# An LSTM over four segment lengths: one interleaved order of its steps, and the low half of each state on VectorE

**Profiler page.** One profiled execution on the slowest core, in us unless ns is written; L12 is line 12 of the kernel. 1 busy time (PEld: TensorE's weight loads), 2 busy tenths in 40 slices (PEclk: granted clock), 3 DMA queues, 4 the chain that ended last, 5 costly groups with the idle time before them and its releaser, 6 DMA issues. The chain is left out here.

```text
span 513.2 us, 7673 instructions
## 1 busy us (share of the span) xinstructions
PE 461.2 (90%) x2418; PEld 386.3 (75%) x2418; DVE 382.2 (74%) x721; ACT 309.3 (60%) x446; POOL 194.6 (38%) x151
## 2 busy tenths in 40 slices
PE   6999996998799799899999899999279999988992
PEld 5999995766578587678889588887158888977992
DVE  2777776578638648858767548888799999678886
ACT  4667655777645544745345633355867886634897
POOL 3444565255634334243132366444032322123430
PEclk9999999999899899999999999999579999989998
DMA  6612210000000000000000000000122210000223
GB/s 197 196 60 61 51 52 1 1 1 0 0 1 0 0 0 0 0 1 0 2 1 1 0 1 0 1 0 0 42 61 63 63 61 1 0 1 1 86 102 140
DMA packets 8520, 16.06 MB, mean 31 GB/s; under 512 B 1456, under 2 KB 1840, under 8 KB 8240
## 3 DMA queue, kind: packets, MB, share of 16 engines
q1 hardware_dynamic: 8496, 15.75, 9.7%
HBM read 11.56 MB, written 4.19 MB: 31 GB/s over the span
## 5 line engine op out<-in xcount | busy, mean ns | idle before, releaser
L568 ACT ACTIVATE gate<-ps,bias_gate 128x1024 f32<-128x1024 f32 (+1 forms) x115 | 118.4, 1083 | 48.8 <-PE ps L1014 45.9
L847 DVE TENSOR_TENSOR gate<-gate,tanh_c 128x1024 f32<-128x1024 f32 (+1 forms) x31 | 44.6, 1438 | 65.1 <-ACT tanh_c L591 64.4
L1014 PE MATMUL ps<-hT_hi,wl_hi 128*128 128x512 f32 (+2 forms) x230 | 75.2, 409 | 14.6 <-ACT gate L568 11.6
L591 ACT ACTIVATE tanh_c<-cell 128x1024 f32<-128x1024 f32 (+1 forms) x32 | 32.9, 1029 | 75.3 <-DVE cell L843 60.5
L464 POOL TENSOR_TENSOR h_rec_lo<-gate,h_rec_hi 128x1024 fp32r<-128x1024 f32 (+1 forms) x16 | 44.6, 2785 | 83.6 <-DVE h_rec_hi L850 83.6
L468 POOL TENSOR_TENSOR hT_lo<-gate,hT_hi 128x512 f32 (+2 forms) x30 | 48.0, 1622 | 74.2 <-DVE hT_hi L853 74.2
L1014 PE MATMUL ps<-hT_hi,wl_lo 128*128 128x512 f32 (+2 forms) x230 | 73.6, 402 | 0.0
L1014 PE MATMUL ps<-hT_lo,wl_hi 128*128 128x512 f32 (+2 forms) x230 | 69.5, 402 | 0.6 <-POOL hT_lo L468 0.6
L1014 PEld LDWEIGHTS ps<-hT_hi,wl_hi 128*128 128x128 f32 x230 | 42.0, 191 | 30.2 <-ACT gate L568 10.9
L1014 PEld LDWEIGHTS ps<-hT_lo,wl_hi 128*128 128x128 f32 x230 | 43.7, 193 | 12.3 <-POOL hT_lo L468 1.3
L1014 PEld LDWEIGHTS ps<-hT_hi,wl_lo 128*128 128x128 f32 x230 | 44.0, 193 | 10.9
(11 more groups left out here) (162 smaller groups left out, 993.0 us busy)
## 6 DMA issues: line engine op xcount, KB each, us to landing
xs<-in_x SPq DMA_DIRECT2D x32, 256.0 KB, 2.6
out<-res SPq DMA_DIRECT2D x14, 256.0 KB, 2.0
wl_raw<-in_WihT SPq DMA_DIRECT2D x1, 1024.0 KB, 5.0
wl_raw<-in_WhhT SPq DMA_DIRECT2D x1, 1024.0 KB, 5.3
out<-res_last SPq DMA_DIRECT2D x2, 256.0 KB, 2.0
adjT_raw<-in_adjT SPq DMA_DIRECT2D x1, 256.0 KB, 2.8
adj_raw<-in_adj SPq DMA_DIRECT2D x1, 256.0 KB, 2.8
layers_raw<-in_layers SPq DMA_DIRECT2D x1, 192.5 KB, 3.9
```

What stands on the lines that cost most here:

```text
L568: nc.scalar.activation(flat(gate[g][par], nw), ps[:, 2 * g:2 * g + 2, 0:nw * HB], GATE_FUNC[g], bias=bias_gate[:, p - 1, r:r + 1]).then_in ...
L591: nc.scalar.activation(flat(tanh_c[par], st["nw"]), flat(cell[cell_slot(st, par)], st["nw"]), ACT.Tanh).then_inc(tanh_ready, 1)
L847: nc.vector.tensor_tensor(go, go, flat(tanh_c[par], nw), ALU.mult).then_inc(h_ready, 1)
L1014: return nc.tensor.matmul(out_, lhsT, rhs, start=start, stop=stop, skip_group_check=True)
```

**Timings so far.**

| | before |
|---|---|
| time, median of 3 (lowest to highest) | 515.69 us (515.24 to 516.47) |
| span of the profiled execution | 513.2 us |
| TensorE matmuls busy | 461.2 us, 90% |
| VectorE busy | 382.2 us, 74% |
| ScalarE busy | 309.3 us, 60% |
| GpSimd busy | 194.6 us, 38% |

**Task.**

```python
h = relu(einsum('ts,bsh->bth', adj, x @ Wg0 + bg0))
h = relu(einsum('ts,bsh->bth', adj, h @ Wg1 + bg1))            # 32 batches, T = 256, 128 features
for p in range(1, 5):                                          # segment length
    nw = T // p
    wins = h[:, :nw * p, :].reshape(B * nw, p, 128)
    last = lstm_last(Wih[p-1], Whh[p-1], bih[p-1], bhh[p-1], wins)   # p steps, state starts at zero
    h = h.at[:, arange(nw) * p + p - 1, :].set(last)           # the next p reads the changed h
x = layernorm(x + h)
x = layernorm(x + edge_attention(x, adj, src, dst))

def lstm_step(h, c, x_t):
    i, f, g, o = split(x_t @ Wih.T + h @ Whh.T + bias)
    c = sigmoid(f) * c + sigmoid(i) * tanh(g)
    return sigmoid(o) * tanh(c), c
```

**Modification.** The steps get a written order, in which jobs of different segment lengths alternate. All loops over steps become straight code. The low half of a new state is computed by VectorE, after the high half; GpSimd keeps only the sums of high and low for p = 4, each of which now waits for a later step's input gate. The cell of a p = 1 step is kept in the buffer of gate G. The tables of the edges move to other steps (from step 16 on to steps 1, 8, 13, 16 and 18).

```diff
+ORDER = ((1, 0, 0), (1, 1, 0), (1, 2, 0), (1, 3, 0), (2, 0, 0), (1, 4, 0), (2, 0, 1), (2, 1, 0), (1, 5, 0), (2, 1, 1),
+         (2, 2, 0), (1, 6, 0), (2, 2, 1), (3, 0, 0), (1, 7, 0), (3, 0, 1), (2, 3, 0), (3, 0, 2), (3, 1, 0), (2, 3, 1),
+         (3, 1, 1), (3, 2, 0), (3, 1, 2), (3, 2, 1), (4, 0, 0), (3, 2, 2), (4, 0, 1), (4, 1, 0), (4, 0, 2), (4, 1, 1),
+         (4, 0, 3), (4, 1, 2), (4, 1, 3))
...
-    ENDS_STEP = N1 + 2 * N2
-    ROWS_STEP = ENDS_STEP + 2
+    ENDS_STEP, ROWS_STEP = 1, 8
+    GATHER_STEP, SCATTER_STEP, LIN_STEP = 13, 16, 18
...
     GpSimd
-            pool.wait_ge(h_high, n + 1)
...
-                last = nc.gpsimd.tensor_tensor(flat(h_rec_lo[slot], nw), o, flat(h_rec_hi[slot], nw).bitcast(F32), ALU.subtract)
...
-                    last = nc.gpsimd.tensor_tensor(los[h], o[:, h, :].rearrange("f (w b) -> f w b", b=HB),
-                                                   his[h].bitcast(F32), ALU.subtract)
-            last.then_inc(h_split, 1)
+        for n, st in enumerate(STEPS):
+            if st["p"] == SK and not st["final"]:
+                pool.wait_ge(gate_ps[GATE_I], n + 2)
                 nc.gpsimd.tensor_tensor(whole, hi.bitcast(F32), lo.bitcast(F32), ALU.add).then_inc(sum_ready, 1)
...
     ScalarE
-                ge(act, h_split if g == GATE_O else c_ready, n - 1)
+                if g == GATE_O and n > 1:
+                    ge(act, h_split, STEPS[n - 2]["kept"])
+                    if STEPS[n - 2]["final"]:
+                        act.wait_ge(last_h, 1)
+                elif g != GATE_O:
+                    ge(act, c_ready, n - 1)
...
+                if g == GATE_I and n > 0 and s == 0:
+                    tanh_cell(n - 1)
+            if not starts_at(n + 1):
+                tanh_cell(n)
...
     VectorE
+        def low_state(n):
+            st = STEPS[n]
+            go = of_step(n)[3]
+            dve.wait_ge(h_high, st["kept"])
+            if parts_of(n) is None:
+                hi, lo = (flat(t[st["slot"]], st["nw"]) for t in (h_rec_hi, h_rec_lo))
+                last = nc.vector.tensor_tensor(lo, go, hi.bitcast(F32), ALU.subtract)
+            else:
+                for h, (hi, lo) in enumerate(zip(*parts_of(n))):
+                    last = nc.vector.tensor_tensor(lo, go[:, h, :].rearrange("f (w b) -> f w b", b=HB), hi.bitcast(F32), ALU.subtract)
+            last.then_inc(h_split, 1)
+
+        for n in range(NS):
+            if n == 0:
+                new_cell(0)
+                continue
+            if STEPS[n - 1]["final"]:
+                last_states(n - 1)
+                new_cell(n)
+                continue
+            new_state(n - 1)
+            if starts_at(n - 1) and starts_at(n):
+                new_cell(n)
+                low_state(n - 1)
+            else:
+                low_state(n - 1)
+                new_cell(n)
+            set_up(n)
+        last_states(NS - 1)
```

More of the change, by code:

```diff
@@ L26 @@
 GATE_FUNC = {GATE_I: ACT.Sigmoid, GATE_G: ACT.Tanh, GATE_F: ACT.Sigmoid, GATE_O: ACT.Sigmoid}
+ORDER = ((1, 0, 0), (1, 1, 0), (1, 2, 0), (1, 3, 0), (2, 0, 0), (1, 4, 0), (2, 0, 1), (2, 1, 0), (1, 5, 0), (2, 1, 1),
[3 rows of a table added]
+SLOT = {(2, 0): 0, (2, 1): 1, (2, 2): 2, (2, 3): 1, (3, 0): 0, (3, 1): 2, (3, 2): 0, (4, 0): 1, (4, 1): 2}
 def lstm_steps(T, skips, job_windows):
-    steps = []
+    starts = {}
     for p in range(1, skips + 1):
-        jobs, w = [], 0
-        for n in job_windows[p]:
-            jobs.append((w, n))
+        w = 0
+        for job, n in enumerate(job_windows[p]):
+            starts[p, job] = (w, n)
             w += n
         assert w == T // p
[L40 to L46, removed]
-    for n, st in enumerate(steps):
[L48 to L57, removed]
+    assert sorted(ORDER) == sorted((p, j, s) for p, j in starts for s in range(p))
+    steps, full, kept = [], 0, 0
+    for p, job, s in ORDER:
+        w0, nw = starts[p, job]
+        final = p == skips and s == p - 1
+        kept += not final
+        steps.append(dict(p=p, job=job, s=s, w0=w0, nw=nw, slot=SLOT.get((p, job)), t0=w0 * p, t1=(w0 + nw) * p,
+                          full=full, final=final, kept=kept))
+        full += s > 0
+    for n, st in enumerate(steps):
+        below = [m for m, o in enumerate(steps) if o["s"] == o["p"] - 1 and o["p"] < st["p"] and o["t0"] < st["t1"] and st["t0"] < o["t1"]]
+        assert all(m < n for m in below)
+        st["need_x"] = steps[max(below)]["kept"] if below else 0
+        own = [m for m, o in enumerate(steps) if (o["p"], o["job"], o["s"] + 1) == (st["p"], st["job"], st["s"])]
+        assert all(m < n for m in own)
+        st["need_h"] = steps[own[0]]["kept"] if own else 0
     return steps
@@ L82, in build @@
     NS = len(STEPS)
-    N1 = len(JW[1])
-    N2 = len(JW[2])
     stacks = {k: ExitStack() for k in ("all", "states", "whole", "weights", "first", "lstm", "edges", "graph", "rows")}
@@ L293, in flat, with starts_at, cell_of @@
         return t[:, :, 0:nw * HB]
[L295 to L318, removed]
+    def starts_at(n):
+        return n < NS and STEPS[n]["s"] == 0
+    def cell_of(st, par):
+        return gate[GATE_G][par] if st["p"] == 1 else cell[st["slot"]]
     SCORES_AT = NK
@@ L333, in build @@
     SOFT_ATTN = [n + ET for n in SOFT_WEIGHT]
-    ENDS_STEP = N1 + 2 * N2
-    ROWS_STEP = ENDS_STEP + 2
-    assert all(STEPS[n]["s"] == 0 for n in range(ENDS_STEP, ROWS_STEP + 1))
+    ENDS_STEP, ROWS_STEP = 1, 8
+    assert all(STEPS[n]["s"] == 0 for n in range(ENDS_STEP + 3)) and all(STEPS[n]["s"] == 0 for n in (ROWS_STEP - 1, ROWS_STEP))
+    ENDS_FULL = next(n for n in range(NS) if STEPS[n]["s"] > 0)
+    assert ENDS_FULL > ENDS_STEP + 2 and ROWS_STEP > ENDS_FULL and STEPS[ROWS_STEP + 1]["s"] > 0
+    GATHER_STEP, SCATTER_STEP, LIN_STEP = 13, 16, 18
     assert T % SK == 0
-    LAST_STEPS = NS - len(JW[SK])
-    assert all((st["p"], st["s"]) == (SK, SK - 1) for st in STEPS[LAST_STEPS:])
+    FINALS = [n for n in range(NS) if STEPS[n]["final"]]
+    assert len(FINALS) == 2 and FINALS[-1] == NS - 1
     SUMS = len(JW[SK]) * (SK - 1)
@@ L453, in _ @@
         assert keys[0] == KEYS
[L455 to L459, removed]
-            pool.wait_ge(h_high, n + 1)
-            o = flat(gate[GATE_O][par], nw)
-            if s < p - 1:
-                last = nc.gpsimd.tensor_tensor(flat(h_rec_lo[slot], nw), o, flat(h_rec_hi[slot], nw).bitcast(F32), ALU.subtract)
-            else:
-                his, los = halves(windows(hT_hi, p), w0, nw, s), halves(windows(hT_lo, p), w0, nw, s)
-                for h in range(2):
-                    last = nc.gpsimd.tensor_tensor(los[h], o[:, h, :].rearrange("f (w b) -> f w b", b=HB),
-                                                   his[h].bitcast(F32), ALU.subtract)
-            last.then_inc(h_split, 1)
-            if p == SK:
-                whole, hi, lo = (windows(t, p)[:, w0:w0 + nw, s, :] for t in (h_whole, hT_hi, hT_lo))
+        for n, st in enumerate(STEPS):
+            if st["p"] == SK and not st["final"]:
+                pool.wait_ge(gate_ps[GATE_I], n + 2)
+                whole, hi, lo = (windows(t, SK)[:, st["w0"]:st["w0"] + st["nw"], st["s"], :] for t in (h_whole, hT_hi, hT_lo))
                 nc.gpsimd.tensor_tensor(whole, hi.bitcast(F32), lo.bitcast(F32), ALU.add).then_inc(sum_ready, 1)
-        lstm_loop(pool, h_low)
         def graph(i, par):
@@ L553, in _, with tanh_cell @@
         stages(act, NK, 4, 6, first)
-        def gates(n, st, par, w0=None):
-            p, s, nw, slot, f = st["p"], st["s"], st["nw"], st["slot"], st["full"]
+        def tanh_cell(m):
+            st, par = STEPS[m], m % 2
+            if m == NS - 1:
+                for h in range(2):
+                    act.wait_ge(c_ready, m + 1 + h)
+                    nc.scalar.activation(flat(tanh_c[par], st["nw"])[:, h], flat(cell_of(st, par), st["nw"])[:, h],
+                                         ACT.Tanh).then_inc(tanh_ready, 1)
+                return
+            act.wait_ge(c_ready, m + 1)
+            nc.scalar.activation(flat(tanh_c[par], st["nw"]), flat(cell_of(st, par), st["nw"]), ACT.Tanh).then_inc(tanh_ready, 1)
+        act.wait_ge(bias_ready, 1)
+        for n, st in enumerate(STEPS):
+            p, s, nw, par = st["p"], st["s"], st["nw"], n % 2
             for g in range(4):
@@ L559, in gates @@
                     continue
-                act.wait_ge(gate_ps[g], (f if g == GATE_F else n) + 1)
-                ge(act, h_split if g == GATE_O else c_ready, n - 1)
-                if g == GATE_O and isinstance(n, int) and n < 2:
+                act.wait_ge(gate_ps[g], (st["full"] if g == GATE_F else n) + 1)
+                if g == GATE_O and n > 1:
[4 more added lines that the diff above has]
+                    ge(act, c_ready, n - 1)
+                if g == GATE_O and n < 2:
                     act.wait_ge(graph_dve, GRAPH_ORDER)
@@ L756, in _ @@
         assert count[0] == GRAPH_ORDER
-        def set_up_first(n):
```

(122 more changed lines are left out.)

**Predicted.** TensorE was taken to set the LSTM stage's pace, idling for gates: 17.3 us that could go, less about 6, leaves 11.3 us of gain. Forecast 504.5 us, range 497 to 511 us.

**Effect.** The kernel now needs 1.0% less time.

The changed kernel takes 510.26 us (509.40 to 511.13) against 515.47 us on the same chip: ratio 0.9896, 95% interval 0.9873 to 0.992. A second measurement gave 509.60 us against 516.20 us, 0.9873 (0.9856 to 0.9889). The gain of 5.2 us (6.6 us the second time) is real, and less than half of what was forecast.

The account below looks back on a forecast made before the run.

Parts of the forecast that it names:

- What could go: LSTM stage: TensorE idle of 13.2 and 0.9 us, clock losses of 2.2 us, about 1 us not shown; 17.3 us in all.
- What is given back: Taken off the 17.3 us: about 6 us, for edge tables at the front and a segment's last two steps.
- tables at the front: Front of the LSTM: short steps still in a row now carry the edge tables' VectorE work, about 3 us lost.
- the last two steps: End of one segment: its last two steps now follow each other directly, about 3 us, two or three VectorE passes.
- Four short steps in a row at the front: Front of the LSTM: four short steps still in a row carry the edge tables' VectorE work, about 3 us.
- Most short steps have a long one beside them: LSTM step order: short steps are mixed with long ones, so most have a long one beside them; no separate size.
- The rival for the slow side: VectorE's low half ahead of the next cell stalls TensorE 1.5 us at 16 recurrent steps: 529 us; slower 0.07.
- The engine: LSTM loop: GpSimd leaves; ScalarE's O gate stops waiting for its low half; VectorE wins back about 0.9 us a step.
- The clock: LSTM stage, stretches where TensorE idles: granted clock losses of 2.2 us were counted among what could go.

**Why the prediction was right in direction and wrong in size.**

The forecast was 504.5 us with 497 to 511 us; the kernel took 510.3 us, inside the range and on the side forecast, with less than half of the 11.3 us gain. The main cause of the gain is the order of the steps: with all of the change but the low halves, which stayed on GpSimd, the kernel took 505.85 us against 515.41 us. The main cause of the shortfall is where VectorE's new and moved work stands in its order. With nothing changed but the place of the edge tables it took 502.55 us, and with the cell put ahead of the low half 504.95 us; about 2.2 us of each difference is a clock fall that the profiles of these two kernels do not show. The two edits were not run together. A short step, below, is the first step of a job, which has no product with the state.

- **What could go.** The forecast counted 17.3 us of idle and lost clock before. The waits before bear this out: 11.6 us for gates, 2.2 us for states, and (0.34 + 0.10 + 0.24) x 5 = 3.4 us of clock, 17.2 us. The sum is right, with some luck: 1.1 of the 13.2 us of idle that it counts up to 360 us lie behind the last LSTM matmul, and 0.9 us of idle from 110 to 115 us is left out.
- **What is given back** was set at 6 us, and this is the step that failed. Left or new after the change are 6.7 us of waits for gates, 3.1 us for a table, and (0.43 + 0.32 + 0.02) x 5 = 3.9 us of clock, 13.7 us in all. The two charges that the forecast made, for tables at the front and for the last two steps, came to about 3.5 us. What it had put at nothing came to about 10 us: 3.1 us for a second table, 3.0 us for the low half ahead of the cell, 2.2 us for a clock fall at the front, and 1.9 us for small waits. By the two sums, 17.2 and 13.7 us, the stage gains 3.5 us; it measured 4.8 us, the rest in gaps that no wait names.
  - "Four short steps in a row at the front" was a miscount. There are six, and three pairs of short steps later. "Most short steps have a long one beside them" does hold, for 12 of 17, but that did not suffice: the stalls of 1.46 and 1.55 us stand at two of the pairs. The six are no burden by themselves: with the tables earlier two of them ran 4.38 us apart, and TensorE did not idle from 95 to 115 us.
  - The first tables (of the edges' ends), charged with about 3 us, cost 1.8 us of stall at 111 to 113 us and, in the first profile, a clock fall behind it (0.68 from 115 to 120 us, 1.6 us). About right, half of it by the clock, which the charge did not speak of; in a second profile of the same kernel the fall stands behind the second table's wait instead (0.73 from 150 to 155 us).
  - The second table (of the adjacency's entries) was left out of the sum. TensorE's forget gate waits for it while VectorE makes it between a low half and a new state: 3.1 us. Made one step earlier, where VectorE else waited 1.1 us, its 2 us of passes cost TensorE no wait.
  - The last two steps, charged with 3 us, cost 0.11 us of idle, and TensorE's gap to the next stage even got 1.3 us shorter (5.1 instead of 6.4 us).
- **The rival for the slow side**, the low half ahead of the cell, was the right mechanism at the wrong size. It was priced at 1.5 us at each of 16 recurrent steps. It costs 1.46 and 1.55 us, but only where two short steps follow a long one; of TensorE's other waits for gates, all but the 1.8 us at the first tables are 0.8 us or shorter. With the cell first those stalls were 0.17 and 0.22 us.
- **The engine.** The forecast had ScalarE's O gate, and so TensorE, wait for GpSimd's low half, and took its removal for a gain: two pieces of 1.67 us become two of 0.69 us, and VectorE's product falls from 2.14 to 1.23 us. Both sizes are right; the path is not. Before, ScalarE waited for a low half 0.5 us at most and 2.7 us in all, and the loop of the short steps, 5.5 us, ran through VectorE's product, the rounding of the high half, the next cell and its tanh, with GpSimd in it only by slowing the product. The Trainium skill, "SBUF — State Buffer", section "Who interferes with whom", says that a VectorE instruction with two SBUF inputs contends with a GpSimd instruction that reads SBUF; the trace agrees, 2,143 ns beside GpSimd and 1,226 ns without (the cell's product, which starts ahead of GpSimd's pass, keeps its 1,217 ns). But with only the low halves moved, in the old order, the kernel took 512.92 us, a gain of 2.5 us, and its short steps came 5.8 us apart instead of 5.5, since the low half (1.29 us) now stood in that loop. In the new order it was worth nothing measurable: with the tables out of the way 502.55 us on VectorE and 502.37 us on GpSimd.
- **The clock** was expected to come back with the idle. It did not: besides the fall behind a stall, 2.2 us went to a fall at the start of the LSTM, seen in both profiles of the changed kernel and in none of its variants. That it belongs to the change is not shown, nor that the executions without a trace had it: four of them had a higher mean clock (0.971 or 0.972 against 0.962 and 0.965) and took at most 1.6 us less.
- **Behind the LSTM** the profiled execution lost 1.75 us more. The granted clock was 0.89 there in a stretch of 10 us that had 1.00 before, which could be 1.1 us of it; this was not followed.

**What to carry to other kernels.**

When work moves to an engine that runs in order, look up what it now stands in front of: a pass of 1.3 us that nobody waits for cost 1.3 us of TensorE where the next chain began behind it, and one place later left stalls of 0.2 us. Fill the engine's own gaps first: two small tables, placed in gaps of 4 and 1 us, took the changed kernel from about 510 to 502.5 us (some 2 us of it a clock fall), about as much as the whole change had gained. An engine's free share (VectorE was busy 68% of the time from 120 to 360 us) says little of a loop through four engines; the spacing of its steps does.

**What the runs showed of the hardware.**

TensorE's granted clock fell to its lower level (0.75 from 85 to 90 us, a stretch with 2.4 us of idle, and 0.57 from 90 to 95 us; pairs of matmuls 0.85 us apart instead of 0.47). Five kernels with 2.4 to 3.1 us of idle there had no fall, and a second profile of the first kernel had it again. It cost 2.2 us from the first LSTM matmul on; what decides it is open.

A VectorE product of two operands of 1,024 float32 columns takes 1,218 and 1,226 ns when GpSimd rests, on the two lines shown of the changed kernel. The Trainium skill, "VectorE: DVE Perf Modes", section "The TRN2 errata — SBUF-src ops pay a fixed extra latency per instruction", gives (N+151)/0.96 ns for a float32 tensor_tensor add, checked there at 512 and 2,048 columns. For 1,024 columns that is an estimate of 1,224 ns, and the trace agrees for the product.
